# Wide attention: scores and weighting in 64x64 fp32 tiles, two accumulator banks, pairs unrolled

**Trace summary.** How to read it: one execution, slowest core, us unless ns; L and a number is a source line. 1 busy time by engine, 2 the same in 40 slices (tenths; PEclk the granted TensorE clock), 3 DMA queues, 4 the chain that set the end, 5 groups by cost and what they waited for, 6 DMA issues and landing times. The chain is left out here.

```text
span 2159.9 us, 28782 instructions
## 1 busy us (share of the span) xinstructions
PE 1973.2 (91%) x10070; PEld 971.0 (45%) x10070; DVE 1313.0 (61%) x1844; ACT 1264.5 (59%) x1530; POOL 108.5 (5%) x171
## 2 busy tenths in 40 slices
PE   2987999899884889799999999999999999999979
PEld 1862222222221776444444445454545454545436
DVE  5481222222214577577777777777777786868676
ACT  1328999999994213555555565555555555555532
POOL 2010000000001000100000000000000000000000
PEclk7999999999997999799999999999999999999989
DMA  4000000000000001000000000000000000000000
GB/s 130 1 2 1 1 1 1 1 1 1 1 1 1 1 10 32 1 1 0 0 1 0 0 0 0 0 0 0 0 0 0 0 0 0 0 0 0 0 1 20
DMA packets 21007, 11.51 MB, mean 5 GB/s; under 512 B 10928, under 2 KB 18736, under 8 KB 20912
## 3 DMA queue, kind: packets, MB, share of 16 engines
q1 hardware_dynamic: 20912, 10.32, 2.0%
HBM read 9.27 MB, written 1.05 MB: 5 GB/s over the span
## 5 line engine op out<-in xcount | busy, mean ns | idle before, releaser
L1414 ACT ACTIVATE s_a_probs<-banks 128x1024 f32<-128x1024 f32 x512 | 506.9, 1023 | 314.6 <-PE banks L1528 312.2
L1528 PE MATMUL banks<-s_a_q_rows,s_a_k_rows 128*128 128x512 f32 x2056 | 555.7, 412 | 4.1 <-issue 3.3
L1547 PE MATMUL banks<-s_a_probs,s_a_values 128*64 128x512 f32 x2048 | 510.0, 608 | 0.0
L948 ACT ACTIVATE s_a_probs<-banks 128x1024 f32<-128x1024 f32 x512 | 475.3, 1072 | 19.6 <-PE banks L1033 19.6
L1528 PEld LDWEIGHTS banks<-s_a_q_rows,s_a_k_rows 128*128 128x128 f32 x2056 | 370.1, 189 | 245.0 <-issue 96.7
L1481 DVE TENSOR_TENSOR s_a_part_sum<-s_a_probs,s_a_part_sum 128x1024 f32<-128x1024 f32 x384 | 466.6, 1249 | 12.8 <-ACT s_a_probs L1414 8.6
L1054 PE MATMUL banks<-s_a_probs,s_a_v_strip 128*32 128x512 f32 x2048 | 273.7, 606 | 0.3 <-ACT s_a_probs L948 0.3
L1547 PEld LDWEIGHTS banks<-s_a_probs,s_a_values 128*64 128x64 f32 x2048 | 118.4, 135 | 229.9 <-issue 219.2
L1460 DVE RECIPROCAL s_a_inverse<-banks 128x512 f32<-128x512 f32 x32 | 107.4, 3358 | 152.9 <-PE banks L1556 152.9
L1033 PE MATMUL banks<-s_a_q_rows,s_a_k_rows 32*128 32x512 f32 x1024 | 131.0, 499 | 59.6 <-ACT s_a_probs L948 48.5
L1033 PEld LDWEIGHTS banks<-s_a_q_rows,s_a_k_rows 32*128 32x128 f32 x1024 | 49.4, 183 | 274.3 <-ACT s_a_probs L948 267.3
(11 more groups left out here) (361 smaller groups left out, 1763.4 us busy)
## 6 DMA issues: line engine op xcount, KB each, us to landing
t_w_all<-in_L_ffn_w_dram SPq DMA_DIRECT2D x1, 2048.0 KB, 8.6
x_tokens<-in_L_attn_x_dram SPq DMA_DIRECT2D x4, 256.0 KB, 4.1
t_w_all<-in_L_ffn_w_dram SPq DMA_DIRECT2D x2, 512.0 KB, 5.8
out_dram<-x_tokens SPq DMA_DIRECT2D x4, 256.0 KB, 2.3
t_b_all<-in_L_ffn_b_dram SPq DMA_DIRECT2D x1, 512.0 KB, 7.9
a_w_all<-in_L_attn_Wq_dram SPq DMA_DIRECT2D x1, 512.0 KB, 4.5
a_w_all<-in_L_attn_Wk_dram SPq DMA_DIRECT2D x1, 512.0 KB, 6.8
a_w_all<-in_L_attn_Wv_dram SPq DMA_DIRECT2D x1, 512.0 KB, 8.1
```

Source lines behind the costliest of these rows:

```text
L948: nc.scalar.activation(probs[:, n % PROBS, :, :], ps[:, bank:bank + 2, :], ACT.Exp, scale=SCALE)\
L1414: nc.scalar.activation(probs[:, j % PROBS, :, :], ps[:, 2 * (j % RING):2 * (j % RING) + 2, :], ACT.Exp, scale=SCALE).then_inc(exp_done, 1)
L1528: ins = nc.tensor.matmul(out, k_rows[:, par, s, kt * P:(kt + 1) * P], q_at(odd)(s, order), start=(order == 0), stop=(order == 1 and last))
L1547: last = nc.tensor.matmul(ps[D * s:D * (s + 1), ACC, :], values[:, par, j, D * s:D * (s + 1)], probs[:, j % PROBS, s, :], start=(j == 0), ...
```

**Starting point.**

| | before |
|---|---|
| time, median of 3 runs | 2162.16 us (2160.65 to 2162.34) |
| profiled execution: time, span | 2161.71 us, 2159.9 us |
| mean granted TensorE clock | 0.971 |
| PE busy | 1973.2 us (91%) |
| DVE busy | 1313.0 us (61%) |
| ACT busy | 1264.5 us (59%) |
| wide attention, 1000 to 2000 us: PE, DVE, ACT busy | 1000.0, 762.9, 550.4 us |
| the same: granted clock | 1.00 |

**Reference program.**

```python
# x: 2048 x 128 after layernorm; Wq, Wk, Wv: 16 heads x 128 x 64; Wp: 1024 x 128
q = einsum('bnd,hde->bhne', x, Wq) / sqrt(64)
k = einsum('bmd,hde->bhme', x, Wk)
v = einsum('bmd,hde->bhme', x, Wv)
attn = softmax(einsum('bhne,bhme->bhnm', q, k), axis=-1)
out = einsum('bhnm,bhme->bnhe', attn, v)
out = swapaxes(out, -1, -2).reshape(B, N, 64 * 16)
x = x_in + out @ Wp + bp
```

**Change tried.**

- q and k are kept as plain fp32 rows, two heads in the two halves of 128 partitions; the high and low parts and the instructions that make them are gone.
- The scores of one head and key tile are two fp32 matmuls of 64 rows by 64 columns (64 keys each).
- The weighting is four fp32 matmuls of 64x64 a key tile: head by half of the keys. The halves of the keys go into two accumulator banks, which VectorE adds at the end of a turn.
- Scores and weighting alternate key tile by key tile; scores stay two key tiles ahead.
- The turns are unrolled with static addresses; GpSimd's copies of weights are gone; in the last pair nothing is projected for a next one. One bank serves all projections.

```diff
-        k_rows = sb("k_rows", [P, 2, 2, S], F32R)
-        q_rows = sb("q_rows", [P, 2, 2, 2, CH], F32R)
+        k_rows = sb("k_rows", [P, 2, S])
+        q_rows = sb("q_rows", [P, 2, CH])
...
-            for pair, par, qc, odd, it in pairs(pool):
-                pool.wait_ge(v_proj, it + 1)
-                flat = w_all[:].rearrange("m w h e -> m w (h e)")
-                nc.gpsimd.tensor_copy(wq_now[:], flat[:, 0, bass.ds((it + 1) // NCH % NP * P, P)])
...
-            for pair, par, qc, odd, it in pairs(act):
...
-                        for dst, src in hi_halves(q_at(1 - odd), ps[:, QV, :], j - 3):
-                            nc.scalar.activation(dst, src, ACT.Copy).then_inc(q_hi, 1)
...
+            for n in range(TOTAL):
+                it, j = n // NT, n % NT
+                more_q, more_kv, pair, qc = made_in(it)
...
+                if j == 3 and more_q:
+                    act.wait_ge(q_proj, it + 1)
+                    nc.scalar.activation(q_rows[:, (it + 1) % 2, :], ps[:, PROJ, :], ACT.Copy).then_inc(q_out, 1)
...
-            def take_weighted(n):
-
-                dve.wait_ge(pv_done, n * NT + PROBS)
+            def take_weighted(it):
+
+                dve.wait_ge(pv_done, (it + 1) * NT)
                 nc.vector.tensor_copy(weighted[:], ps[:, ACC, :]).then_inc(acc_copied, 1)
+                dve.wait_ge(acc_copied, 2 * it + 1)
+                nc.vector.tensor_tensor(weighted[:], ps[:, ACC + 1, :], weighted[:], ALU.add).then_inc(acc_copied, 1)
...
-                    if j in (5, 6):
-                        dve.wait_ge(q_hi, it * 4 + (2 * j - 8))
-                        for dst, src, hi in lo_halves(q_at(1 - odd), ps[:, QV, :], j - 5):
-                            last = nc.vector.tensor_tensor(dst, src, hi.bitcast(F32), ALU.subtract)
...
-            def score(out, par, s, kt, odd, last):
-
-                for order in range(2):
-                    ins = nc.tensor.matmul(out, k_rows[:, par, s, kt * P:(kt + 1) * P], q_at(odd)(s, order),
-                                           start=(order == 0), stop=(order == 1 and last))
+            def score(bank, it, s, kt, last):
+
+                par = it // NCH % 2
+                for c in range(2):
+                    ins = nc.tensor.matmul(ps[half(c), bank, :], k_rows[half(s), par, kt * P + D * c:kt * P + D * (c + 1)],
+                                           q_rows[half(s), it % 2, :], start=True, stop=last)
                 return ins
...
+            def weigh(n):
+
+                it, j = n // NT, n % NT
+                pair = it // NCH
+                if j == 0 and it > 0:
+                    pe.wait_ge(acc_copied, 2 * it)
+                    pe.wait_ge(v_out, pair * NCH)
+                for r in range(2):
+                    for s in range(2):
+                        last = nc.tensor.matmul(ps[half(s), ACC + r, :], values[half(r), pair % 2, j, half(s)],
+                                                probs[half(r), n % PROBS, s, :], start=(j == 0), stop=(j == NT - 1))
+                last.then_inc(pv_done, 1)
...
                 for j in range(NT):
...
+                    n = it * NT + j
+                    pe.wait_ge(exp_done, n + 1)
+                    if n + RING < (TOTAL if not guarded else (it + 1) * NT):
+                        scores(n + RING)
+                    weigh(n)
+                    if j == 1 and more_q:
+                        next_queries(it)
+                    if j == 3 and it > 0 and not guarded:
+                        sums(it - 1)
+                    if j == 5 and more_kv:
+                        next_keys(it)
...
```

More of the change, by code:

```diff
@@ L1152, in attention_wide @@
     NI = NP * NCH
+    TOTAL = NI * NT
     RING, PROBS = 2, 8
-    ACC, EPI, QV, KB = 4, 5, 6, 7
+    ACC, EPI, PROJ = 4, 6, 7
     ADDS = NT - 2
+    TURNS = 2
     with ExitStack() as ctx:
@@ L1165, in attention_wide, with half @@
         w_all, wp = k.a1_w, k.a1_wp
-        k_rows = sb("k_rows", [P, 2, 2, S], F32R)
-        q_rows = sb("q_rows", [P, 2, 2, 2, CH], F32R)
+        k_rows = sb("k_rows", [P, 2, S])
+        q_rows = sb("q_rows", [P, 2, CH])
         values = sb("values", [P, 2, NT, P])
[L1172 to L1194, removed]
+        def half(i):
+            return slice(D * i, D * (i + 1))
         with ExitStack() as prep:
@@ L1239, in _ @@
                 for s in range(2):
-                    nc.gpsimd.memset(halves_one[D * s:D * (s + 1), D * s:D * (s + 1)], 1.0).then_inc(filled, 1)
+                    nc.gpsimd.memset(halves_one[half(s), half(s)], 1.0).then_inc(filled, 1)
                 pool.wait_ge(filled, 3)
@@ L1250, in piece @@
                     act.wait_ge(piece_done, i + 1)
[L1251 to L1258, removed]
+                    nc.scalar.activation(piece_home(i), ps[:, piece_bank(i), :], ACT.Copy).then_inc(piece_taken, 1)
                 for n in range(POWERS):
@@ L1311, in power @@
                             g = side * NP + p
-                            half = slice(D * s, D * (s + 1))
                             if n == 0:
@@ L1315, in power @@
                             else:
-                                left = right = gram[half, n - 1, g, :]
-                            last = nc.tensor.matmul(ps[half, 2 * n + side, p * D:(p + 1) * D], left, right,
+                                left = right = gram[half(s), n - 1, g, :]
+                            last = nc.tensor.matmul(ps[half(s), 2 * n + side, p * D:(p + 1) * D], left, right,
                                                     start=True, stop=True)
@@ L1346, in _ @@
                 piece(POWERS)
[L1347 to L1350, removed]
                 for i in range(POWERS + 1, PIECES):
+                    if i == POWERS + 2:
+                        pe.wait_ge(filled, 3)
+                        pe.wait_ge(summed_rows, 1)
+                        nc.tensor.matmul(ps[:, 0, 0:2 * NP], halves_one[:], norm[:, 0:2 * NP], start=True, stop=True)\
+                            .then_inc(summed_all, 1)
                     piece(i)
@@ L1375, in attention_wide, with made_in @@
         block = ctx.enter_context(nc.Block())
[L1377 to L1385, removed]
+        def made_in(it):
+            pair, qc = it // NCH, it % NCH
+            return it + 1 < NI, pair + 1 < NP, pair, qc
@@ new lines, in _ @@
+            for n in range(TOTAL):
+                it, j = n // NT, n % NT
+                more_q, more_kv, pair, qc = made_in(it)
+                act.wait_ge(score_done, n + 1)
+                if n >= PROBS:
+                    act.wait_ge(pv_done, n - PROBS + 1)
+                    act.wait_ge(summed, (n - PROBS) // NT * ADDS + additions_over((n - PROBS) % NT))
+                bank = 2 * (n % RING)
+                nc.scalar.activation(probs[:, n % PROBS, :, :], ps[:, bank:bank + 2, :], ACT.Exp, scale=SCALE)\
+                    .then_inc(exp_done, 1)
+                if j == 3 and more_q:
+                    act.wait_ge(q_proj, it + 1)
+                    nc.scalar.activation(q_rows[:, (it + 1) % 2, :], ps[:, PROJ, :], ACT.Copy).then_inc(q_out, 1)
+                if j == 7 and more_kv:
+                    act.wait_ge(k_proj, it + 1)
+                    nc.scalar.activation(k_rows[:, (pair + 1) % 2, qc * CH:(qc + 1) * CH], ps[:, PROJ, :], ACT.Copy)\
+                        .then_inc(k_out, 1)
+                if j == 12 and more_kv:
+                    act.wait_ge(v_proj, it + 1)
+                    nc.scalar.activation(values[:, (pair + 1) % 2, qc * TPC:(qc + 1) * TPC, :], ps[:, PROJ, :], ACT.Copy)\
+                        .then_inc(v_out, 1)
@@ L1467, in add_to_x @@
                 nc.vector.tensor_tensor(rows, rows, ps[:, EPI, :].rearrange("p (i m) -> p i m", m=M), ALU.add)\
                     .then_inc(x_added, 1)
-            for pair, par, qc, odd, it in pairs(dve):
+            for it in range(NI):
                 if guarded:
                     row_maxima(it)
-                dve.wait_ge(total_ready, it + 1)
+                if it > 0:
+                    dve.wait_ge(total_ready, it)
                 for j in range(2, NT):
-                    dve.wait_ge(exp_done, it * NT + (j + 1 + RING))
+                    dve.wait_ge(exp_done, it * NT + (j + 1))
@@ L1482, in dve_program @@
                         .then_inc(summed, 1)
-                    if j == 3 and not guarded:
-                        with dve.If(it > 0):
-                            divide(it)
-                    if j in (5, 6):
-                        dve.wait_ge(q_hi, it * 4 + (2 * j - 8))
-                        for dst, src, hi in lo_halves(q_at(1 - odd), ps[:, QV, :], j - 5):
-                            last = nc.vector.tensor_tensor(dst, src, hi.bitcast(F32), ALU.subtract)
-                        if j == 6:
-                            last.then_inc(q_lo, 1)
@@ L1492, in dve_program @@
-                    if j in (8, 9):
-                        dve.wait_ge(k_hi, it * 2 + (j - 7))
```

(158 more changed lines are left out.)

96 lines of the change are left out of this document (31 added, 65 removed).

**Forecast.** TensorE was taken to bound the wide attention, its time the sum of its groups. Gains of 77 (key tiles), 9 (last pair) and 3 (first rows) less 19 us of stall gave 70 us, so 2092 us, between 2045 and 2150.

**After the run.** Change in run time: -3.8%.

The changed kernel takes 2079.89 us (median of 4 runs, 2078.01 to 2082.24) against 2161.4 us for the kernel before on the same chip: a ratio of 0.9624, with a 95% interval of 0.9607 to 0.964, or 82 us less.

The account below looks back on a forecast made before the run.

Parts of the forecast that it names:

- TensorE sets the pace; the sum goes by its groups: Wide attention: TensorE is busy without a gap, ScalarE and VectorE have slack; scores plus weighting take 1.97 us a key tile.
- Four quarter tiles run at once, and both groups take 0.91 us, 77 us gained: Wide attention's scores and weighting: 1.82 us a key tile together, 0.15 less, over 512 key tiles.
- The reason given, no more change of shape: Score and weighting groups: estimated at 0.91 us each since the tile shape no longer changes between them.
- The first weighting of a turn stalls 0.6 us for copy and addition, 19 us: Start of 32 turns: weighting waits for a 0.69 us copy and a similar addition, behind one 0.9 us score group.
- The last pair's projections, 9 us: Last pair: keys and values no longer projected in four of 32 turns of about 36 us, 9 us gained.
- the first rows' subtractions, 3 us: First rows: their subtractions go, about 3 us gained.
- The strongest way to the other side, second passes that hold the queue so that only two tiles overlap: Weighting or scores: 0.3 us a key tile more, 154 us back, about 2246 us; chance of slower 0.13.
- forecast of 70 us: Whole kernel: net gain of 70 us, so 2092 us; chance of faster 0.83.

**Why the prediction was right, with two errors that cancelled.**

The main cause of the 82 us is that TensorE, which sets the pace, does two key tiles in 3.44 us and not 3.91: 0.47 x 256 = 120 us. Two things make it up. The kernel before changed the shape of its tiles twice in every two key tiles; at 0.155 us a change that is 0.31 us, and with 64x64 tiles for both products there is no change left. And its eight whole-array fp32r score matmuls took 2.04 us where sixteen fp32 passes of 64x64 take 1.88 with the same changes around them: 0.16 us, most of it pace (0.232 us a matmul against 0.214 for the same work, 8 x 0.018 = 0.14). The first was tested by order alone: with the weighting back in 128x64 tiles, the kernel takes 2181.12 us when scores and weighting alternate by one key tile and 2105.85 us when they alternate by two, the same matmuls otherwise. The second was tested with the weighting kept in 128x64 tiles and the order by two key tiles: 2131.0 us with whole-array fp32r scores, 2105.85 us with 64x64 ones. The Trainium skill, TensorEngine Tiling (Array Packing), section "Tiling Modes", says that "Changing tiling mode (not just tile) drains the TensorE"; the traces agree, with 0.97 us for a weighting group ahead of another shape against 0.86.

Part of the 120 us is given back. Point by point:

- *TensorE sets the pace; the sum goes by its groups.* Right: in all eight kernels the turn follows the groups.
- *Four quarter tiles run at once, and both groups take 0.91 us, 77 us gained.* The mechanism was right, the size was not: they take 0.86 us, and 0.24 us a key tile are gained. The reason given, no more change of shape, is the larger of the two. For the weighting it was priced at 0.03 us a key tile and brought 0.08: its 1.87 us for two key tiles were read as 2 x 0.94 when they are 0.86 and then 1.01 with the change of shape. The scores were to gain 0.12 us and gained 0.16, half of it by the changes of shape and half because whole-array fp32r scores are slower than the same work in fp32 tiles, which the forecast did not name.
- *What was left out:* the queries', keys' and values' projections, the sums and the output product are five groups of another shape in each turn. Before, the queries and the output product stood between weighting and scores, where a change of shape was due anyway, and the sums (128x64) had the shape of the weighting; after it, every one makes two changes. The output product is the plainest: it added 0.89 us to its turn before and adds 1.25 now, 1.09 with 0.11 more ahead and 0.05 behind. The keys and values split a weighting group before, which cost them two changes each, then as now. Summed in this way from the groups' starts, the five took 5.05 us of a turn before and take 6.10 now, about 32 us over the kernel. The turns bear it out: from the first weighted copy to the last, 31 turns, 118 us from the key tiles and 12 from the last pair, less 27 for the late first weighting, should have been gained, and 70.7 were. No run took these groups by themselves.
- *The first weighting of a turn stalls 0.6 us for copy and addition, 19 us.* The mechanism was right, the size too small: it starts 0.86 us late, 27 us in all. With the addition left out of the kernel it takes 2057.84 us, 22 us less, and 0.13 us a turn stay for the copy.
- *The last pair's projections, 9 us, and the first rows' subtractions, 3 us.* The last four turns together are about 12 us shorter than four others of the changed kernel, and the way from the first transpose to the first scores 5.9 us shorter than before (25.7 to 19.8); both a little more than forecast.
- *The strongest way to the other side, second passes that hold the queue so that only two tiles overlap.* It did not happen: loads and passes advance in fours every 0.43 us.

That the forecast of 70 us and the measured 82 lie so close is luck: the key tiles brought 43 us more than forecast, and against them stand about 32 us for the five other groups, which the forecast did not have, and 8 us more of stall. With 12 and 6 us for the last pair and the first rows the terms as measured come to 79 us (120 + 12 + 6 - 27 - 32). The rest lies about the first turn, which is 2.9 us shorter than its key tiles explain; there the granted clock of the kernel before was 0.84 and 0.81 in the two stretches of 10 us from 900 us on, and 1.00 in the changed kernel. That the clock is the cause of these 2.9 us was not tested.

Unrolling itself did not speed the groups up: with the old tiles in the unrolled program two key tiles still took 3.92 us. Yet that kernel, at 2131.0 us, was 31 us faster than the one before through what surrounds the groups: the shorter preparation, the last pair, and a key projection that no longer splits a weighting group. Recutting the scores then brought 25 us (2105.85), recutting the weighting and alternating key tile by key tile 26 (2079.89). So 51 of the 82 us need the new tiles.

**What to carry to other kernels.**

Count the changes of tile shape on TensorE per unit of work and price each from the trace, by a group with its own shape on both sides against one with another shape there: here 0.155 us, in a loop of 2 us a key tile. Count the groups outside the inner loop too: here they took back 32 of 120 us. Give all products of the inner loop the same shape even if the array is no fuller for it, or put groups of one shape side by side; half of such a change (one product recut, the other not) was slower than none where the two products alternated by one key tile (2181.12 us against 2161.4 before), and faster where they alternated by two (2105.85). And when a second accumulator is drained at the end of a turn, put enough independent TensorE work ahead of the next accumulation to cover both reads: here they last 1.4 us and the group ahead 0.86. No run here tried that.

**What the runs showed of the hardware.**

- A change of shape costs in rows and in columns. Between 128x64 and 64x64 it is 0.155 us each way. Between 64x64 and 64x128 it is 0.21 on the way in, as the first 128-column loads stand open (0.18 us), and 0.15 on the way back: the steps between passes at the change and behind it are 0.54 and 0.53 us in, 0.53 and 0.48 back, where undisturbed ones are 0.43.
- Four 64x64 fp32 matmuls at once and two 128x64 have the same pace, a pass every 0.43 us, and the loads of 64 columns (0.15 us for four) are hidden in a run of one shape. Of 64x128 no undisturbed step is seen.
- Whole-array fp32r matmuls of 512 columns start 0.232 us apart at full granted clock, each with a load of 0.188 us that begins with the matmul before it. Why it is not 0.214 was not tested.
